# Mixture-of-experts layer in split fp32: expert 1's low weights on VectorE, a wait between GpSimd's subtractions, the rounded first-layer rows on ScalarE

### What does this kernel compute?

```python
x = rotate(x, theta, phi)                       # (16, 256, 256): 4096 tokens of 256 features
h = layernorm(x) * ln_g + ln_b
h = (h - h.mean(1)) * rsqrt(h.var(1) + 1e-8)    # over the 256 tokens of a sequence
h = h * gamma[:, None] + beta[:, None]          # gamma, beta: a small network of the subject id
probs = softmax(h_flat @ router_w)              # 8 experts
gates, idx = top_k(probs, 2); gates = gates / gates.sum(-1)
combine[token, idx] = gates
hid = relu(einsum('nd,edf->nef', h_flat, exp_w1) + exp_b1)   # 256 -> 1024
eout = einsum('nef,efd->ned', hid, exp_w2) + exp_b2          # 1024 -> 256
out = x + einsum('ned,ne->nd', eout, combine)                # float32
```

### What does the change do?

Three parts. GpSimd no longer subtracts expert 1's low weights: VectorE does, in two instructions of 128x2048 at the end of its second step, ahead of the next tile's biases and gates. GpSimd's 16 subtractions of later experts each wait for the one before (a new semaphore, `w_pieces`). The high half of `hid` is written by ScalarE, one copy of 128x1024 behind every four evictions, instead of by VectorE.

```diff
--- before.py
+++ after.py
@@ -253,6 +253,7 @@
         stage_in = sem("stage_in")
         w_high = sem("w_high")
         w_ready = sem("w_ready")
+        w_pieces = sem("w_pieces")
         got_in = [sem(f"got_in{i}") for i in range(UNROLL)]
         hin_t = sem("hin_t")
         hin_high = sem("hin_high")
@@ -274,6 +275,7 @@
         N_IDS, N_HYPER, N_STYLE, N_FEATURES = 2, 2, 4, 6
         N_CONSTS = 9
 
+        half = FC * ET // 2
         counts = {}
 
         def load_count(eng):
@@ -468,21 +470,6 @@
                            exp_w2[0].rearrange("(c p) d -> p c d", p=P)).then_inc(first_w_in, 16)
             pool.wait_ge(rotated, 4)
             load_expert(1)
-            def split_static(e):
-                for q in range(PIECES):
-                    cols = slice(q * PIECE, (q + 1) * PIECE)
-                    hi = slice(2 * e * WE + cols.start, 2 * e * WE + cols.stop)
-                    lo = slice(hi.start + WE, hi.stop + WE)
-                    last = nc.gpsimd.tensor_tensor(wts[:, lo], stage[:, cols], wts[:, hi], ALU.subtract)
-                last.then_inc(w_ready, 1)
-
-            def split_expert_1():
-
-                pool.wait_ge(w_high, 2)
-                split_static(1)
-                pool.wait_ge(w_ready, 2)
-                load_expert(2)
-
 
             for g, pairs in enumerate(GROUPS):
                 pool.wait_ge(slots_ready, g + 1)
@@ -494,8 +481,8 @@
                                 out=sent, out_offset=bass.IndirectOffsetOnAxis(ap=slot_u[:, k, i:i + 1], axis=0),
                                 in_=rows[:, i, :], in_offset=None).then_inc(rows_sent[n % RB], 16)
 
-            split_expert_1()
-
+            pool.wait_ge(w_ready, 2)
+            load_expert(2)
 
             for i in range(3):
                 pool.wait_ge(x_out[i], 16 * len(range(i, PAIRS, 3)))
@@ -529,11 +516,13 @@
                         more = pool.value_load(table[0:1, T_LOAD, bass.ds(t, 1)], min_val=0, max_val=E - 1)
                         pool.wait_ge(w_high, e + 3)
                         for q in range(PIECES):
+                            if q:
+                                pool.wait_ge(w_pieces, e * (PIECES - 1) + q)
                             last = nc.gpsimd.tensor_tensor(wts[:, bass.ds(slot * (2 * WE) + (WE + q * PIECE), PIECE)],
                                                            stage[:, q * PIECE:(q + 1) * PIECE],
                                                            wts[:, bass.ds(slot * (2 * WE) + q * PIECE, PIECE)],
                                                            ALU.subtract)
-                        last.then_inc(w_ready, 1)
+                            last.then_inc(w_pieces if q + 1 < PIECES else w_ready, 1)
                         with pool.If(more > 0):
                             pool.wait_ge(w_ready, e + 3)
                             load_expert(more)
@@ -691,6 +680,13 @@
                                                             bias=b1[:, i, k:k + 1])
                                 if k % 2 == 1:
                                     last.then_inc(hid_read, 1)
+                                if k % (FC // 2) == FC // 2 - 1:
+                                    h = k // (FC // 2)
+                                    cols = slice(h * half, (h + 1) * half)
+                                    if later(s, 3) and h == 0:
+                                        act.wait_ge(l2_done, (t - 1) * ETB)
+                                    act.wait_ge(hid_read, t * HB + (h + 1) * (HB // 2))
+                                    nc.scalar.copy(hid_hi[:, i, cols], hid[:, cols]).then_inc(hid_high, 1)
 
                 if first_before_next(s):
                     evict()
@@ -1006,7 +1002,6 @@
             dve.wait_ge(slots_ready, len(GROUPS))
             nc.vector.tensor_copy(pad_at[:], carry[0:1, :]).then_inc(pad_idx, 1)
             link(nc.vector.tensor_scalar(thresholds[:, 0:1], thresholds[:, 0:1], -1.0, None, ALU.add))
-            half = FC * ET // 2
 
             def tile_meta(t, i, k, e, reused):
 
@@ -1038,8 +1033,6 @@
                                 dve.wait_ge(l2_done, (t - 1) * ETB)
                             for h in range(2):
                                 cols = slice(h * half, (h + 1) * half)
-                                dve.wait_ge(hid_read, t * HB + (h + 1) * (HB // 2))
-                                nc.vector.tensor_copy(hid_hi[:, i, cols], hid[:, cols]).then_inc(hid_high, 1)
                                 dve.wait_ge(hid_high, t * 2 + (h + 1))
                                 nc.vector.tensor_tensor(hid_lo[:, i, cols], hid[:, cols], hid_hi[:, i, cols],
                                                         ALU.subtract).then_inc(hid_low, 1)
@@ -1050,6 +1043,10 @@
                 else:
                     low_rows()
                     split_hid()
+                if isinstance(s, int) and s == 1:
+                    dve.wait_ge(w_high, 2)
+                    low_first(slice(2 * WE, 2 * WE + DC * FF), stage[:, 0:DC * FF])
+                    low_first(slice(2 * WE + DC * FF, 3 * WE), stage[:, DC * FF:WE]).then_inc(w_ready, 1)
                 if exists(s, 2):
                     with if_real(dve, s - 2, sure):
                         t, i = s - 2, (u - 2) % 2
```

### What did one profiled run look like?

The page is one execution under the profiler, slowest core; times in us unless marked ns, Lnnn a source line. Parts: engine busy times, 40 slices in busy tenths (PEclk is TensorE's granted clock), DMA queues, the critical chain, the costliest instruction groups (busy, mean ns, idle before and its releaser), DMA issues.

```text
span 563.0 us, 12094 instructions
## 1 busy us (share of the span) xinstructions
PE 503.5 (89%) x3417; PEld 469.3 (83%) x3418; DVE 345.1 (61%) x880; ACT 269.1 (48%) x573; POOL 306.2 (54%) x291
## 2 busy tenths in 40 slices
PE   0485767899799999999999999999999999999992
PEld 0485756798699999989999999999999999899992
DVE  4978788884646475467546574556645573755751
ACT  4788968243233534544453534444454535344430
POOL 3114678788925783495339533854287427733233
PEclk9999999999799999999999999999999999999997
DMA  4796543367464244307331742264224432223113
GB/s 121 259 348 203 183 163 128 105 190 188 135 152 60 40 141 91 55 19 215 48 53 23 204 59 40 36 187 76 38 38 169 68 64 40 40 40 38 21 19 40
DMA packets 41738, 58.19 MB, mean 103 GB/s; under 512 B 5504, under 2 KB 35328, under 8 KB 41568
## 3 DMA queue, kind: packets, MB, share of 16 engines
q0 software_dynamic: 18208, 35.27, 27.8%
q1 hardware_dynamic: 23168, 22.38, 14.4%
q10 hardware_dynamic: 320, 0.04, 0.0%
HBM read 32.40 MB, written 25.28 MB: 102 GB/s over the span
## 4 chain that ended last, share of the span: by engine, by line
PE 56%; POOL 10%; issue 8%; DVE 5%; ACT 4%; DMA 4%; ACTq 1%; DVEq 1%; SPq 0%; POOLq 0%
PE ps L1224 25%; PE ps L1261 19%; PE ps L1263 10%; POOL sent_rows L493 7%; PE ps L1206 2%; POOL wts L532 2%; DMA out_dram<-y,dest 2%; DVE hid_hi L1042 1%; DMA sent_rows<-rows,slot_u 1%; ACT hid L689 1%; DVE y_raw L1064 1%; ACT wts L719 1%; DVE y_raw L1061 1%; ACT h_t L598 1%; ACT z L586 1%
## 5 line engine op out<-in xcount | busy, mean ns | idle before, releaser
L1224 PE MATMUL ps<-hin_hi,wts 128*128 128x256 f32 x1184 | 219.9, 284 | 1.9 <-DVE hin_lo L1027 1.3
L519 POOL DMA_INDIRECT out_dram<-y,dest x74 | 122.2, 1651 | 172.8 <-ACT y L708 103.1
L1261 PE MATMUL ps<-wts,hid_hi 128*128 x592 | 212.3, 399 | 1.8 <-DVE y_raw L1064 1.4
L1224 PEld LDWEIGHTS ps<-hin_hi,wts 128*128 128x128 f32 x1184 | 185.1, 190 | 2.5 <-issue 2.4
L1263 PE MATMUL ps<-wts,hid_lo 128*128 x592 | 166.8, 282 | 0.0
L1224 PE MATMUL ps<-hin_lo,wts 128*128 128x256 f32 x592 | 166.7, 282 | 0.0
L689 ACT ACTIVATE hid<-ps,b 128x256 f32<-128x256 f32 x296 | 113.2, 487 | 71.0 <-DVE dest L1019 62.6
L1261 PEld LDWEIGHTS ps<-wts,hid_hi 128*128 128x128 f32 x592 | 112.3, 190 | 28.2 <-issue 2.6
L1263 PEld LDWEIGHTS ps<-wts,hid_lo 128*128 128x128 f32 x592 | 112.5, 190 | 0.0
L708 ACT ACTIVATE y<-y_raw,gate 128x256 f32<-128x256 f32 x74 | 37.6, 510 | 156.4 <-DVE y_raw L1064 146.2
L1224 PEld LDWEIGHTS ps<-hin_lo,wts 128*128 128x128 f32 x592 | 112.4, 190 | 0.0
(11 more groups left out here) (178 smaller groups left out, 375.0 us busy)
## 6 DMA issues: line engine op xcount, KB each, us to landing
stage<-in_L_cond_exp_w_dram POOLq DMA_DIRECT2D x14, 1024.0 KB, 8.5
got<-sent_rows SPq DMA_DIRECT2D x37, 265.0 KB, 3.3
xin<-in_x_dram SPq DMA_DIRECT2D x8, 512.0 KB, 5.5
out_dram<-xr SPq DMA_DIRECT2D x8, 512.0 KB, 3.5
sent_rows<-pad_rows SPq DMA_DIRECT2D x9, 265.0 KB, 5.8
out_dram<-y,dest POOLq DMA_INDIRECT x74, 3.9
hid<-in_L_cond_exp_w_dram POOLq DMA_DIRECT2D x1, 1024.0 KB, 8.1
first_w<-in_L_cond_exp_w_dram POOLq DMA_DIRECT2D x1, 1024.0 KB, 10.3
```

The costliest lines, as they stand in the source:

```text
L519: nc.gpsimd.indirect_dma_start(out=out, out_offset=bass.IndirectOffsetOnAxis(ap=dest[:, i, r:r + 1], axis=0), in_=y[:, i % 2, r, :], in_of ...
L1224: last = nc.tensor.matmul(hid_ps[:, k // 2, (k % 2) * ET:(k % 2 + 1) * ET], wts[:, off:off + P], part[:, i, tokens], start=(c == 0 and w = ...
L1261: nc.tensor.matmul(y_ps[r], hid_hi[:, i, tokens], w_sides[:, bass.ds(slot, 1), :, cols], start=(k == 0), stop=(k == FC - 1), skip_group_ch ...
```

### How fast was the old version?

| | |
|---|---|
| median of 3 runs | 564.15 us (563.14 to 571.71) |
| profiled execution | 564.73 us, span 563.0 us |
| granted TensorE clock, mean | 0.987 of full |
| busy over the span | PE 503.5 us (89%), DVE 345.1 (61%), ACT 269.1 (48%), POOL 306.2 (54%) |
| scatters of rows, L493 | x64, mean 1067 ns; 967 ns where nothing disturbs them |
| high half of hid, L1042 (DVE) | x74, mean 794 ns |
| low half of hid, L1044 (DVE) | x74, mean 1300 ns |
| low weights, L532 (GpSimd) | x96, mean 913 ns |

### What did the forecast say?

It took TensorE to bound the kernel from the first tile on. Terms of 2.7 + 1.5 and perhaps half a microsecond of low clock made about 4.5 us more: 568.5 us, between 563 and 573.5.

### Faster or slower?

New time over old: 1.0376, so slower.

The kernel after took 585.17 us (median of 10, 584.54 to 588.02) where the kernel before took 564.21 in the same comparison: a ratio of 1.0376, 95% interval 1.0339 to 1.0413. It is slower by 3.8%, outside the forecast range of 563 to 573.5. The ratio leaves out three of the ten runs of the kernel before (571.71 to 573.18 us), which fell in a slower state of the chip. The profiled execution has a span of 585.3 us against 563.0, at nearly the same mean clock (0.986 and 0.987), so 22.3 us are to be found.

A forecast was written before the change was run, and what follows sets the result against it.

The forecast's parts named there:

- scatters that VectorE's subtractions hold up: Start: GpSimd's row scatters run beside VectorE's two new subtractions; last scatter, its landing and the tile load about 2.7 us later.
- a load that collides: Start: expert 2's load moves to about 140 us, on top of a tile load; 1 to 2 us, summed as 1.5.
- low clock: Perhaps half a microsecond lost to low clock, added to the sum of the start's terms.
- 1.0 us of slack behind a weight copy: Loop: last low half ended at 305.39 us, its reader started at 306.43; no wait of TensorE was expected.
- 0.4 us later in a quiet tile: Loop: ScalarE's evictions and copies in series end the pair 0.4 us later than before, with no wait of TensorE.
- the hole where TensorE waits for tile 4's rows: Start: TensorE's one large idle time, 3.50 us, ending at 149.66 us; only moving it or opening another counts.
- its way to a better time: Start: casts leaving VectorE free the scatters as much as subtractions hold them, and the earlier load harms nothing: 563.5 us.
- 2.5 forecast: Start: second tile's evictions and third tile's low rows come late; TensorE may stop about 2.5 us, out of the later hole.
- the waits between GpSimd's subtractions hide: Loop: semaphores between GpSimd's pieces were to hide, with no wait of TensorE expected.

### Why was the prediction wrong?

**What it forecast.** It took TensorE as the bound of the whole loop, put the change's cost at the start of the pipeline only (2.7 us for scatters that VectorE's subtractions hold up, 1.5 us for a load that collides, perhaps 0.5 us of low clock, rounded to 4.5 us in all) and gave 568.5 us, with a chance of 0.04 for slower by over 2%. The kernel took 585.17.

**The main cause.** ScalarE and VectorE hand each tile back and forth: biases and gates (VectorE), evictions (ScalarE), high and low halves of hid, additions for y_raw, the second layer's result (VectorE), its scaling and the rounding of the next rows (ScalarE), their low half and the next tile's biases (VectorE). This is a ring, and a turn of it is the time from one tile's first eviction to the next tile's. Moving the high half of hid from VectorE to ScalarE made the ring longer, and the ring became the bound. With this part alone the kernel took 583.88 us (1.0388, 1.0369 to 1.0407, of the kernel before); with the other two parts and not this one, 565.19. In a quiet tile (one without a weight copy) the stretch from the first eviction to the end of the last subtraction grew from 5.4 us (251.99 to 257.41) to 6.5 us (254.57 to 261.09), because ScalarE makes evictions and copies one behind another, where VectorE had made the first copy and subtraction beside the second four evictions, and because its copy of 128x1024 takes 1.05 us where VectorE's takes 0.69. Over the five tiles of an expert, with one weight copy of 3.62 us among them, the turns sum to 62.17 us against 58.52 before, and TensorE needs 58.6. The difference comes back as lateness of TensorE, a step of 3.3 to 3.6 us at four changes of expert and of 1.6 us at the first of the five.

**The step that failed.** The prediction said that there is 1.0 us of slack behind a weight copy, between the end of the last low half and the second layer that reads it, that the last low half would come at the same time there and 0.4 us later in a quiet tile, and that TensorE would therefore not wait. It read slack at one point of one tile as if each tile began afresh. But the evictions of a tile wait for the same VectorE and ScalarE streams that the tile before has to leave, so lateness is carried over. Before, the two turns around a weight copy (15.31 and 12.04 us) lost 3.9 us on TensorE's 11.7 us a tile, and the three quiet turns (10.11 to 10.88 us) made 4.0 us good, just enough; the waits of TensorE for y_raw at two changes of expert (0.71 and 0.66 us) already told that next to nothing was left. After, the two turns lose 4.5 us (16.10 and 11.81), the three quiet ones (11.19 to 11.86 us) make only 0.9 us good, and the other 3.6 us are paid. The stretch of the tile behind a weight copy did grow by only 0.2 us, from 6.9 to 7.1, much as forecast; it began late, because the quiet tiles ahead of it had taken longer. Even the slack was read at the wrong wait: the second layer's first matmul at 306.43 us also needs an addition for y_raw that VectorE makes behind the last low half, and this ended at 306.18 us (305.76 + 0.42), 0.25 us ahead and not 1.0.

**The size.** It was off too: 0.4 us was forecast for a quiet tile, 1.1 us came. The forecast's own terms give 0.7 us there: evictions 3.03, two copies at 0.95 and the last subtraction 1.23 make 6.16 us where the kernel before took 5.42. The copies took 1.05 us and not 0.95 (0.2 us more), and the changes from evictions to copies and on to the subtraction the rest. The Trainium skill (ScalarE: Activation LUTs, What ACT_TABLE_LOAD costs) gives an activation with immediate scale and bias 186 ns and 0.833 ns an element, by which an estimate for 1024 columns is 1039 ns; the trace agrees, with 1.05 us.

**What shows that it is the ring, and not ScalarE's load or the place of the copies.** With ScalarE untouched and VectorE's copy of the second half made twice, 0.7 us more for each tile, the kernel before went to 587.32 us (1.0376, 1.0193 to 1.0559), with steps of the same kind, although VectorE was busy 63% of the span. With the change in full, but the weight copy cut from 3.62 to 0.62 us (512 of its 4096 columns), the kernel took 565.79 us: the ring then fits under TensorE's time, and the copies on ScalarE cost nothing that can be seen in the loop. With the copies moved behind all evictions it took 580.82 us, 4.4 us less than with the full change: four of the five steps stayed at 2.5 to 2.9 us. So the place of the copies can be a part of the loss, but not the larger one.

**The end.** The prediction put nothing on it. With the ring late, TensorE waited 3.75 us for y_raw in front of the last tile's second layer and made its next matmuls at 0.63 us apiece instead of 0.39 until 571.5 us. The granted clock read 0.85 there (565 to 570 us) and 0.81 (570 to 575), so it was at its lower level for part of the time. The end is 5.5 us longer in all. By the order of the program the waits show here because no first layer is left to fill the time; no run tests this.

**What held, and what was smaller.** At the start, up to the hole where TensorE waits for tile 4's rows, the mechanisms were as forecast, the sizes in part. Two scatters beside VectorE's two subtractions took 1.90 us each instead of 0.97, 1.9 us more together where 2.7 was forecast. The others lost less than before, so that the last scatter began only 0.7 us later (137.27 us against 136.56) and landed 1.2 us later (144.11 against 142.87). That fits what the prediction named as its way to a better time, that the casts which leave VectorE free the scatters: with ScalarE's copies alone, tile 5 came 2.2 us earlier than in the kernel before. The load of expert 2, now at 139 us, lay on the tile load, which took 4.36 us instead of 2.85: 1.5 us, as forecast. TensorE stopped for 2.75 us ahead of the third tile's first layer (2.5 forecast). Tile 4's transposes began 2.83 us later; 1.5 us of this were gone by the next tile's. In both traces TensorE's clock is at the lower of its levels for a while behind the hole: the granted clock was 0.50 from 150 to 155 us and 0.91 from 155 to 160 before, 0.70 and 0.95 after, so less of the work fell on the lower level: the clock gave time back where half a microsecond of loss was forecast. The start's share at tile 5 is 1.36 us, and 2.8 us in the kernel without ScalarE's copies. The forecast that the waits between GpSimd's subtractions hide was right: they add 0.2 us apiece, and the kernel with them and without ScalarE's copies lost 0.4% in all (565.19 us), its loop without a step.

### What carries over to other kernels?

Where in-order engines hand a tile back and forth, add up one full turn (from an instruction to the same instruction of the next tile) and compare the average turn, rare work such as a weight copy included, with the bounding engine's time per tile; a busy share of 50 or 60% and the slack at one wait tell nothing about it. Work that is moved from one engine of such a ring to the other shortens nothing unless it thereby runs beside the other's work, and here it had run beside it before. A small wait of the bounding engine that comes only at rare events (1.4 us in all, here) can be the sign that the ring is at its limit; time added to one of its engines on purpose (0.7 us a tile, here) tells.

### What did the runs show of the hardware?

Beside GpSimd's subtractions VectorE's own instructions grow: in the kernel before its copy of 128x1024 took 0.69 us alone, 0.80 to 1.23 beside them and once 2.96, its subtraction 1.23 alone and up to 1.65 beside them. The Trainium skill (GPSIMD Engine Reference, Specifications) names SBUF interfaces that the two engines share, with contention where VectorE's instruction has two SBUF inputs or runs in a mode with two ports; the subtraction has two SBUF inputs, and its numbers agree. In the kernel after, ScalarE's copy did not move: 1044 to 1056 ns over all 74. Spacing GpSimd's pieces with a wait did not free VectorE: in the kernel after, its subtraction beside them took up to 1.81 us. Nor did it make the pieces shorter. Their mean was 913 ns in the kernel before, 918 with the spacing and VectorE's copies, 856 with ScalarE's copies and no spacing, and 827 with both, so it is mainly the copies' leaving VectorE that frees GpSimd.
